# Local attention in a four-block kernel: exponentials normalised before the transposes, values as the stationary operand

## The chip, the cores and the metric

The kernel runs on one NeuronCore of one Trainium2 chip. The metric is the device time of one execution in microseconds (us), and less is better. The core has five engines with an in-order instruction stream each: TensorE (PE: matmuls, with their weight loads shown apart as PEld), VectorE (DVE), ScalarE (ACT), GpSimd (POOL) and SyncE (SP), which here only issues DMAs. They meet through semaphores.

## The reference, cut to what matters

The program computes four blocks one after another on x of shape (16, 256, 128), each with a residual and layer norms around it: a Nystrom attention, a stack of two layers of local attention and feed-forward, a causal attention and a mixture of experts. The change touches the local attention, which runs twice for each of the 16 sequences, with 8 heads of width 64:

```
sim = jnp.einsum('bhwid,bhwjd->bhwij', bq, bk)       # each query block of 64 sees its own and the previous 64 keys
sim = jnp.where(mask, -jnp.finfo(sim.dtype).max, sim)
attn = jax.nn.softmax(sim, axis=-1)
out = jnp.einsum('bhwij,bhwjd->bhwid', attn, bv)
...
x = x + o @ wo                                        # o: (b, n, 512)
```

## The kernel before, in words

Everything is float32. A matmul of float32 operands shows as two MATMUL instructions in the profile, each with its weight load; a transpose shows as one. A sequence is two tiles of 128 tokens.

First comes a pass that makes landmark kernels for all sequences, then the Nystrom attention (about 210 to 1450 us of the span), then, from about 1450 us, everything else ("the sequences"). Four lanes work at a time, each on its own sequence, so there are four periods of four sequences. Each lane has its own buffers and two banks of PSUM. For each engine a lane has a Python generator, and `interleave` writes the instruction streams in rounds: in each round every lane appends one step to every engine's stream, lane 0 first. A step ends at a `yield`. In the sequences the lanes start 6 rounds apart. All engines are in order, so a step of one lane that waits holds up the steps of the other lanes behind it.

The local attention of a lane (`pe_local`, `act_local`, `dve_local`, `pool_local`) takes 27 rounds. In the first nine PE projects queries, keys and values (L846), ACT copies (L931) and squares (L936) them, and POOL applies the rotary tables in rounds 1 to 7 (L1063, L1064, L1072, L1077) and norms the keys (L1094, then the memset L1098); the text calls this work of POOL "the ropes". PE turns queries and keys in rounds 6 and 8 (L853). Then a loop over four pairs of heads, `c`, takes four rounds a turn:

- round 0: PE scores (L883), DVE adds the band and takes row maxima (L816), then negates them (L1029)
- round 1: ACT exponentials, four of them (L976)
- round 2: PE six transposes (L892), ACT copies them out of PSUM in one instruction (L981)
- round 3: PE products of turned exponentials as weights with 65 columns of values, the last a column of ones that yields the sums (L900, L902), 12 MATMUL instructions; DVE reciprocal (L1036) and multiplication (L1038) into `o_rows`

After the loop PE turns `o_rows` by eight transposes (L908), ACT (L985) and DVE (L1042) copy the halves into `o_turn`, and PE multiplies by `wo` (L915). The feed-forward of the layer follows (8 rounds; L1129, L1136 on PE). The causal block of the same kernel (L1239, L1248, L1255) has a product with values as weights in four column tiles, L1255, and is not changed.

## Time and profile before

| what | value |
|---|---|
| runs of the kernel before | median 3099.88 us (3097.41 to 3100.36, 3 runs) |
| the profiled execution | 3098.02 us, of which the span is 3096.7 us |
| PE busy / ACT / DVE / POOL over the span | 2711.4 / 1945.4 / 1957.8 / 1266.3 us |
| mean granted clock of TensorE | 0.947 |

Busy time of PE is that of pipelined matmuls, whose records overlap; how fast a group goes is read from the distance between starts. Idle time of an engine is followed by what released it.

### The profile page before, as it was taken

The numbers are of one execution on the slowest core, as the hardware profiler recorded it, in microseconds if no ns is written. First come the engines' busy times: TensorE is split into PE (matmuls) and PEld (weight loads), VectorE is DVE, ScalarE is ACT, GpSimd is POOL, SyncE is SP. The second block draws the span as 40 slices with busy tenths as digits, with TensorE's granted clock in tenths as the row PEclk, the third lists the DMA queues.
The fourth block names the chain that finished last, engine by engine and source line by source line (L and its number), as shares of the span: only waits on it lengthen the run. The fifth ranks groups of instructions, "written<-read, shape, count | busy, mean of one in ns | idle before, by whom it ended". The sixth has DMA issues, their size and how long they took to land.

```text
span 3096.7 us, 58204 instructions
## 1 busy us (share of the span) xinstructions
PE 2711.4 (88%) x21827; PEld 2160.5 (70%) x21827; DVE 1957.8 (63%) x6285; ACT 1945.4 (63%) x4822; POOL 1266.3 (41%) x1316
## 2 busy tenths in 40 slices
PE   4769999999999999999889877998879988699886
PEld 2338888888888888888577644777547775476754
DVE  4336666666666666667666568565586656766655
ACT  4645555555545545554778776786768878578784
POOL 2434444444334443444845107561065710458100
PEclk9969999999999999999999988998989989799996
DMA  4220000000000000000000000000000000000000
GB/s 156 100 98 12 15 17 16 11 15 15 15 15 15 15 15 12 15 8 1 1 1 1 1 5 11 1 1 1 1 11 5 1 1 1 11 4 1 1 1 8
DMA packets 40922, 49.35 MB, mean 16 GB/s; under 512 B 4416, under 2 KB 35264, under 8 KB 40640
## 3 DMA queue, kind: packets, MB, share of 16 engines
q1 hardware_dynamic: 40640, 45.64, 4.4%
q8 instruction: 172, 2.82, 0.4%
q14 instruction: 110, 0.90, 0.1%
HBM read 26.75 MB, written 18.87 MB: 15 GB/s over the span
## 4 chain that ended last, share of the span: by engine, by line
PE 64%; ACT 14%; DVE 11%; issue 3%; POOL 2%; POOLq 0%; DVEq 0%
PE psum L485 10%; PE psum L490 10%; PE psum L846 4%; PE psum L900 3%; PE psum L1239 3%; ACT work L976 3%; ACT work L1282 2%; PE psum L1129 2%; PE psum L1248 2%; ACT work L1287 2%; PE psum L448 2%; PE psum L915 2%; PE psum L456 2%; PE psum L477 2%; PE psum L883 2%
## 5 line engine op out<-in xcount | busy, mean ns | idle before, releaser
L707 POOL TENSOR_TENSOR work<-work 128x544 f32<-128x544 f32 (+1 forms) x384 | 444.9, 1160 | 726.5 <-DVE work L638 679.8
L485 PE MATMUL psum<-work 128*128 128x136 f32 x3072 | 422.6, 281 | 20.1 <-DVE work L644 19.2
L490 PE MATMUL psum<-work 128*128 128x136 f32 x3072 | 429.9, 284 | 7.4 <-DVE work L638 7.4
L490 PEld LDWEIGHTS psum<-work 128*128 128x128 f32 x3072 | 381.0, 190 | 49.1 <-issue 38.3
L485 PEld LDWEIGHTS psum<-work 128*128 128x128 f32 x3072 | 382.5, 190 | 35.5 <-DVE work L644 24.6
L577 ACT ACTIVATE work<-work 128x544 f32<-128x544 f32 (+1 forms) x320 | 184.9, 589 | 329.5 <-DVE work L644 329.5
L638 DVE SCALAR_TENSOR_TENSOR work<-work,psum 128x544 f32<-128x544 f32 x384 | 276.5, 720 | 146.3 <-PE psum L485 144.8
L644 DVE SCALAR_TENSOR_TENSOR work<-psum,work 128x544 f32<-128x544 f32 x320 | 230.1, 722 | 139.2 <-PE psum L490 121.0
L846 PE MATMUL psum<-b_wqkv,feat 128*128 128x512 f32 x384 | 200.3, 647 | 46.3 <-ACT work L931 35.9
L816 DVE CUSTOM_DVE_ANT_0 work<-psum,c_bias 128x128 f32<-128x128 f32 (+1 forms) x512 | 152.0, 354 | 136.4 <-PE psum L1239 136.3
L976 ACT ACTIVATE work<-work,small 128x128 f32<-128x128 f32 (+1 forms) x512 | 222.1, 511 | 19.3 <-DVE small L1029 18.7
L1282 ACT ACTIVATE work<-work,small 128x128 f32<-128x128 f32 (+1 forms) x512 | 188.0, 443 | 7.6 <-DVE small L816 7.4
L900 PE MATMUL psum<-values,work 128*128 128x65 f32 x1024 | 160.9, 281 | 34.0 <-ACT work L981 33.8
L556 ACT ACTIVATE work<-psum,small 128x256 f32<-128x256 f32 x256 | 100.3, 474 | 138.3 <-DVE small L619 138.3
L1072 POOL TENSOR_TENSOR work<-work,b_rope 128x512 f32<-128x512 f32 x128 | 160.2, 1272 | 50.6 <-ACT k_turn L936 50.3
L900 PEld LDWEIGHTS psum<-values,work 128*128 128x128 f32 x1024 | 141.5, 198 | 56.4 <-ACT work L981 47.6
L816 DVE CUSTOM_DVE_ANT_0 work<-psum,b_band 128x128 f32<-128x128 f32 (+1 forms) x512 | 134.7, 319 | 67.5 <-PE psum L883 66.6
L585 ACT ACTIVATE work<-psum,small 128x128 f32<-128x128 f32 x512 | 139.6, 400 | 45.3 <-DVE small L661 45.3
L786 POOL TENSOR_TENSOR x<-x,stream 128x256 f32<-128x256 f32 x48 | 34.8, 726 | 309.1 <-DVE stream L755 309.1
L1077 POOL TENSOR_TENSOR work<-work 128x512 f32<-128x512 f32 x128 | 160.0, 1272 | 0.0
L1239 PE MATMUL psum<-k_turn,work 32*128 32x128 f32 (+1 forms) x1024 | 122.4, 361 | 30.3 <-ACT work L1287 29.8
L846 PEld LDWEIGHTS psum<-b_wqkv,feat 128*128 128x128 f32 x384 | 69.7, 201 | 110.1 <-issue 66.6
(230 smaller groups left out, 6228.9 us busy)
## 6 DMA issues: line engine op xcount, KB each, us to landing
kern<-k_turn SPq DMA_DIRECT2D x32, 512.0 KB, 2.6
k_turn<-kern SPq DMA_DIRECT2D x64, 256.0 KB, 2.8
stream<-in_x SPq DMA_DIRECT2D x4, 512.0 KB, 6.1
x<-in_x SPq DMA_DIRECT2D x16, 128.0 KB, 2.3
out<-stream SPq DMA_DIRECT2D x16, 128.0 KB, 1.9
b_wqkv<-in_b_wqkv SPq DMA_DIRECT2D x2, 768.0 KB, 5.2
f_w<-in_f_w SPq DMA_DIRECT2D x2, 341.0 KB, 6.1
b_rope<-in_b_rope SPq DMA_DIRECT2D x2, 256.0 KB, 4.7
```

What stands on the lines that cost most here:

```text
L485: mm = pe.matmul(out_of(j), st[:, j, 0:P], st[:, j, :], start=True, stop=True)
L490: mm = pe.matmul(out_of(j), diff[:, j, 0:P], diff[:, j, :], start=True, stop=True)
L577: act.activation(part[:, :, columns], st[:, :, columns], ACT.Copy, scale=3.375 * SIGMA / 2.75).then_inc(*did("act.part"))
L638: dve.scalar_tensor_tensor(out=pairs_of(diff), in0=pairs_of(st[:, :, :]), scalar=-3.5 * s, in1=two[:, :, 0:2 * MW], op0=ALU.mult, op1=ALU. ...
L644: dve.scalar_tensor_tensor(out=pairs_of(st[:, :, :]), in0=two[:, :, 0:2 * MW], scalar=-1.0 / (2.75 * s ** 2), in1=pairs_of(lin), op0=ALU.m ...
L707: pool.tensor_tensor(lin[:, :, columns], part[:, :, columns], diff[:, :, columns], ALU.subtract).then_inc(*did("pool.lin"))
L816: mark = dve.tensor_tensor_reduce(out=ex[:, lo:hi], in0=psum[:, 2 * lane + h, lo:hi], in1=bias[:, lo:hi], scale=1.0, scalar=LOWEST if op = ...
L846: pe.matmul(psum[:, 2 * lane + i, :], hT[:, i * P:(i + 1) * P], wqkv[layer][:, kind * INNER:(kind + 1) * INNER], start=True, stop=True).th ...
L900: mm = pe.matmul(out, et[:, h, i * P:(i + 1) * P], values[lane][:, 0, 2 * c + h, :], start=True, stop=(i == 0))
L976: mark = act.activation(ex[:, h, lo:hi], ex[:, h, lo:hi], ACT.Exp, bias=sm[:, 4 + 2 * h + i:5 + 2 * h + i], scale=eights[:, i:i + 1])
L1239: mm = pe.matmul(psum[:, 2 * lane + h, lo:hi], q_t[part_of, i * P:(i + 1) * P], k_turn[lane][part_of, 2 * (g // 2) + c, 0:hi - lo], start= ...
L1282: mark = act.activation(ex[:, h, lo:hi], ex[:, h, lo:hi], ACT.Exp, bias=sm[:, 4 + 2 * h + i:5 + 2 * h + i], scale=-1.0)
```

## The change

It does four things. The exponentials now also leave their row sums in `sm[:, 8:12]` (`accum_out`). DVE takes the reciprocals of those sums in round 2 of the turn, and POOL multiplies the exponentials by them (two instructions, for 128 and 192 columns of each of two heads) before PE turns them; this puts one more round into each turn of the loop, so that a turn has five. The product of values and exponentials is turned about: the values (128 x 64) are the weights, one head in each of two column tiles of 64, and the turned exponentials move (256 and 128 columns). Its result stands in PSUM as `wo` needs it, so a DVE copy of 256 columns replaces the multiplication, and the eight transposes, the two copies after the loop and one round there are gone. A local attention has 30 rounds in place of 27.

```diff
@@ pe_local, the loop over c
                 if c:
-                    pe.wait_ge(*at("dve.o"))
+                    pe.wait_ge(*at("dve.o_turn"))
...
                 yield
                 yield
+                yield
+                pe.wait_ge(*at("pool.normed"))
                 for h in range(2):
-                    pe.wait_ge(*at(f"act.exped{h}"))
                     for n in range(3):
                         mm = pe.transpose(psum[:, 2 * lane + h, n * P:(n + 1) * P], ex[:, h, n * P:(n + 1) * P], ident[:, :])
-                    mm.then_inc(*did(f"pe.turned{h}"))
+                mm.then_inc(*did("pe.turned"))
                 yield
                 pe.wait_ge(*at("act.et"))
-                for h in range(2):
-                    for i in range(TPS):
-                        out = b0[:, 65 * (2 * h + i):65 * (2 * h + i) + 65]
-                        mm = pe.matmul(out, et[:, h, i * P:(i + 1) * P], values[lane][:, 0, 2 * c + h, :], start=True, stop=(i == 0))
-                        if i:
-                            mm = pe.matmul(out, et[:, h, 2 * P:KEYS], values[lane][:, 1, 2 * c + h, :], start=False, stop=True)
+                for i in range(TPS):
+                    for h in range(2):
+                        mm = pe.matmul(b0[64 * h:64 * h + 64, i * P:SEQ], values[lane][:, i, 2 * c + h, 0:HD_B],
+                                       et[:, h, 2 * P * i:2 * P * i + SEQ - P * i], start=(i == 0), stop=(i == 1))
                 mm.then_inc(*did("pe.o"))
                 yield
-            pe.wait_ge(*at("dve.o"))
-            for i in range(TPS):
-                for c in range(4):
-                    mm = pe.transpose(psum[:, 2 * lane + i, c * P:(c + 1) * P], o_rows[:, i, c * P:(c + 1) * P], ident[:, :])
-                mm.then_inc(*did(f"pe.turned{i}"))
-            yield
-            pe.wait_ge(*at("act.o_turn"))
             pe.wait_ge(*at("dve.o_turn"))
@@ act_local
                         mark = act.activation(ex[:, h, lo:hi], ex[:, h, lo:hi], ACT.Exp, bias=sm[:, 4 + 2 * h + i:5 + 2 * h + i],
-                                              scale=eights[:, i:i + 1])
-                    mark.then_inc(*did(f"act.exped{h}"))
-                yield
-                act.wait_ge(*at("pe.turned1"))
+                                              scale=eights[:, i:i + 1], accum_out=sm[:, 8 + 2 * h + i:9 + 2 * h + i])
+                mark.then_inc(*did("act.exped"))
+                yield
+                yield
+                act.wait_ge(*at("pe.turned"))
                 act.activation(et, both(lane)[:, :, 0:KEYS], ACT.Copy).then_inc(*did("act.et"))
...
-            act.wait_ge(*at("pe.turned0"))
-            act.activation(o_turn[:, :, 0:P], quarters(psum[:, 2 * lane, :]), ACT.Copy).then_inc(*did("act.o_turn"))
-            yield
@@ dve_local
+                dve.wait_ge(*at("act.exped"))
+                dve.reciprocal(sm[:, 8:12], sm[:, 8:12]).then_inc(*did("dve.inv"))
+                yield
                 yield
                 dve.wait_ge(*at("pe.o"))
-                o = b0[:, 0:260].rearrange("p (h i e) -> p h i e", h=2, i=2)
-                dve.reciprocal(pair(8), o[:, :, :, HD_B]).then_inc(*did("dve.inv"))
-                dve.wait_ge(*at("dve.inv"))
-                dve.tensor_tensor(o_rows[:, :, c * P:(c + 1) * P].rearrange("p i (h d) -> p h i d", h=2), o[:, :, :, 0:HD_B],
-                                  bc(pair(8), HD_B), ALU.mult).then_inc(*did("dve.o"))
-                yield
-            dve.wait_ge(*at("pe.turned1"))
-            dve.tensor_copy(o_turn[:, :, P:SEQ], quarters(b1)).then_inc(*did("dve.o_turn"))
-            yield
+                dve.tensor_copy(o_turn[:, c, :], b0[:, 0:SEQ]).then_inc(*did("dve.o_turn"))
+                yield
@@ pool_local
-            for _ in range(4 * (HEADS_B // 2) + 2):
-                yield
+            for c in range(HEADS_B // 2):
+                yield
+                yield
+                pool.wait_ge(*at("dve.inv"))
+                inv = sm[:, 8:12].rearrange("p (h i) -> p h i", h=2)
+                for i, (lo, hi) in enumerate(SPANS_B):
+                    mark = pool.tensor_tensor(ex[:, :, lo:hi], ex[:, :, lo:hi], bc(inv[:, :, i], hi - lo), ALU.mult)
+                mark.then_inc(*did("pool.normed"))
+                yield
+                yield
+                yield
+            yield
```

On POOL, at a place where the ropes of one lane end and those of the next begin (third lane, layer 1 of the first four sequences), the stream before has nothing but ropes:

```order
L1063 TENSOR_TENSOR work<-work,b_rope 128x8x32
L1064 TENSOR_TENSOR work<-work,b_rope 128x8x32
L1072 TENSOR_TENSOR work<-work,b_rope 128x512 x2
L1077 TENSOR_TENSOR work<-work 128x512 x2
L1094 TENSOR_TENSOR work<-work,small 128x512 x2
L1098 MEMSET work 128x2x64
L1063 TENSOR_TENSOR work<-work,b_rope 128x8x32
```

The stream of the changed kernel at such a place (L1048, L1049, L1057, L1062, L1079 and L1083 are the same instructions as L1063, L1064, L1072, L1077, L1094 and L1098 before; L1093 are the two new ones):

```order
L1057 TENSOR_TENSOR work<-work,b_rope 128x512 x2
L1093 TENSOR_TENSOR work<-work,small 128x2x128
L1093 TENSOR_TENSOR work<-work,small 128x2x192
L1062 TENSOR_TENSOR work<-work 128x512 x2
L1093 TENSOR_TENSOR work<-work,small 128x2x128
L1093 TENSOR_TENSOR work<-work,small 128x2x192
L1048 TENSOR_TENSOR work<-work,b_rope 128x8x32
L1049 TENSOR_TENSOR work<-work,b_rope 128x8x32
```

Pairs of the new instructions now stand between the ropes of other lanes. Counted over the whole stream, between the memsets of the four lanes in one layer there stand 1, 2 and 3 such pairs, and from the last memset of a layer to the first of the next 10.

On PE, where several lanes are in the loop over pairs of heads, the stream before has two lanes' products side by side (L900 and L902 twice over each), since the lanes stand 6 rounds apart and a turn has 4:

```order
L892 MATMUL psum<-ident,work 128x128 x6
L883 MATMUL psum<-k_turn,q_turn 128x128 x2
L883 MATMUL psum<-k_turn,q_turn 128x192 x2
L892 MATMUL psum<-ident,work 128x128 x6
L900 MATMUL psum<-values,work 128x65 x2
L902 MATMUL psum<-values,work 128x65
L900 MATMUL psum<-values,work 128x65 x2
L902 MATMUL psum<-values,work 128x65
L900 MATMUL psum<-values,work 128x65 x2
L902 MATMUL psum<-values,work 128x65
```

The same kind of place in the changed kernel (L882 is L883 before; L899 is the new product):

```order
L892 MATMUL psum<-ident,work 128x128 x6
L1112 MATMUL psum<-ident,feat 128x128 x2
L882 MATMUL psum<-k_turn,q_turn 128x128 x2
L882 MATMUL psum<-k_turn,q_turn 128x192 x2
L899 MATMUL psum<-work,values 64x256 x2
L899 MATMUL psum<-work,values 64x128 x2
L882 MATMUL psum<-k_turn,q_turn 128x128 x2
L882 MATMUL psum<-k_turn,q_turn 128x192 x2
L892 MATMUL psum<-ident,work 128x128 x6
```

With five rounds a turn the lanes stand at different places of their turns, and each round holds one lane's scores, one lane's transposes and one lane's product.

## Rows read from the trace of the kernel before

**Rows 1.** The page: busy time, and the chain that ended last

```profile
PE 2711.4 (88%) x21827; PEld 2160.5 (70%) x21827; DVE 1957.8 (63%) x6285; ACT 1945.4 (63%) x4822; POOL 1266.3 (41%) x1316
...
PE 64%; ACT 14%; DVE 11%; issue 3%; POOL 2%; POOLq 0%; DVEq 0%
```

**Rows 2.** Busy time by stretch: local attention and feed-forward, second period

```profile
1870.00:2110.00 240.00, 211.10 (x1390) 160.91 (x1389) 162.24 (x582) 184.40 (x400) 152.55 (x166) 0.95 0.02 4
1905.00:1957.00 52.00, 45.05 (x300) 32.62 (x300) 39.23 (x132) 43.71 (x101) 47.88 (x52) 0.97 0.02 6
1957.00:1989.00 32.00, 30.88 (x249) 25.95 (x246) 18.83 (x96) 24.39 (x51) 1.61 (x4) 1.00 0.01 2
1989.00:2072.00 83.00, 77.82 (x487) 58.81 (x486) 48.91 (x159) 69.32 (x148) 71.63 (x77) 0.95 0.00 1
```

**Rows 3.** The chain by line: windows 1500:1700, 1890:2120, 2290:2520, 2690:2920

```profile
by line: PE psum L846 11.1%; ACT work L976 9.6%; PE psum L900 8.9%; PE psum L883 6.5%; PE psum L892 6.1%; PE psum L915 5.5%; PE psum L1129 5.5%; DVE c_bias L1507 4.5%; PE psum L853 4.3%; PE psum L902 4.2%; PE psum L908 2.6%; ACT work L981 2
by line: PE psum L846 12.6%; PE psum L900 9.8%; ACT work L976 8.6%; PE psum L883 6.2%; PE psum L1129 6.0%; PE psum L915 5.6%; PE psum L853 5.2%; PE psum L892 5.0%; PE psum L902 4.8%; PE psum L908 3.5%; ACT work L981 2.8%; PE psum L1136 2.6%
by line: PE psum L846 12.6%; ACT work L976 9.3%; PE psum L900 9.0%; PE psum L883 6.2%; PE psum L1129 6.0%; PE psum L915 5.6%; PE psum L892 5.0%; PE psum L853 4.4%; PE psum L902 4.4%; PE psum L1136 3.1%; PE psum L908 3.1%; ACT work L981 2.8%
by line: PE psum L846 12.0%; PE psum L900 9.7%; ACT work L976 9.3%; PE psum L1129 6.0%; PE psum L883 5.9%; PE psum L915 5.6%; PE psum L892 5.5%; PE psum L902 4.7%; PE psum L853 4.6%; PE psum L1136 3.1%; PE psum L908 3.1%; ACT work L981 2.8%
```

**Rows 4.** The chain in order: start, us, what; two lanes' products

```profile
2088.84 0.45 PE psum L900 x4
...
2090.18 0.23 PE psum L1123 x2
```

**Rows 5.** PE in order of time: the causal block's product in column tiles

```profile
2142.41 0.84 PE L1255 MATMUL psum<-work,c_values 128*9 128x256 f32 x16 [0.90 <-ACT work L1287]
2143.18 0.92 PE L1239 MATMUL psum<-k_turn,work 32*128 32x128 f32 x8
```

**Rows 6.** Weight loads in order of time, around scores in row tiles

```profile
1961.52 0.52 PEld L883 LDWEIGHTS psum<-k_turn,q_turn 64*128 64x128 f32 x8 [0.17 <-issue]
1962.27 0.64 PEld L892 LDWEIGHTS psum<-ident,work 128*128 128x128 f32 x6 [0.23 <-issue]
```

**Rows 7.** ACT in order of time; last a line's ns min/median/max

```profile
62.98 0.36 ACT L310 ACTIVATE work<-psum,small 128x128 f32<-128x128 f32 x1
...
63.32 0.36 ACT L310 ACTIVATE work<-psum,small 128x128 f32<-128x128 f32 x1
...
267.31 2.17 ACT L585 ACTIVATE work<-psum,small 128x128 f32<-128x128 f32 x8 [1.57 <-DVE small L661]
...
2059.98 3.40 ACT L976 ACTIVATE work<-work,small 128x128 f32<-128x128 f32 x8
...
L985 ACT ACTIVATE work<-psum x32: 578/597/599, 1552.7 to 2924.2; 128x512 f32<-128x512 f32 x32
```

**Rows 8.** Groups by shape on POOL: busy us, mean ns

```profile
L1094 POOL TENSOR_TENSOR work<-work,small 128x512 f32<-128x512 f32 x64 | 65.5, 1045 | 3.7 <-ACT small L945 3.7
L712 POOL TENSOR_TENSOR work<-q_turn,pick 128x256 f32<-128x256 f32 x64 | 39.2, 613 | 0.0
```

**Rows 9.** What POOL waited for, 1989 to 2072 us

```profile
POOL work L1072 <- ACT k_turn L936: 8.8, 8, 2.5
POOL work L1063 <- ACT work L931: 6.0, 3, 4.4
```

**Rows 10.** Groups by shape on DVE: busy us, mean ns

```profile
L1038 DVE TENSOR_TENSOR work<-psum,small 128x256 f32<-128x256 f32 x128 | 54.3, 424 | 4.4
L1042 DVE COPY work<-psum 128x512 f32<-128x512 f32 x32 | 22.1, 692 | 11.6 <-PE psum L908 11.4
L337 DVE RECIPROCAL small<-small 128x4 f32<-128x4 f32 x64 | 9.6, 169 | 37.0 <-ACT work L310 37.0
```

**Rows 11.** POOL in order of time: the memsets of neighbouring lanes

```profile
2033.16 0.21 POOL L1098 MEMSET work<- 128x128 f32 x1
...
2052.51 0.23 POOL L1098 MEMSET work<- 128x128 f32 x1
```

More of the change, by code:

```diff
@@ L827, in b_views @@
             ex, et = (work[lane][:, n, 0:2 * KEYS].rearrange("p (h k) -> p h k", h=2) for n in range(2))
-            o_rows = work[lane][:, 2, :].rearrange("p (i c) -> p i c", i=TPS)
-            o_turn = work[lane][:, 0, :].rearrange("p (c t) -> p c t", c=4)
-            return x_q, x_k, t2, squares, ex, et, o_rows, o_turn
+            o_turn = work[lane][:, 2, :].rearrange("p (c t) -> p c t", c=4)
+            return x_q, x_k, t2, squares, ex, et, o_turn
         def pe_local(lane, layer, here):
@@ L834, in pe_local @@
             hT = feats[lane]
-            x_q, x_k, t2, squares, ex, et, o_rows, o_turn = b_views(lane)
+            x_q, x_k, t2, squares, ex, et, o_turn = b_views(lane)
             b0 = psum[:, 2 * lane, :]
@@ L921, in act_local @@
             did, at = seq.of(lane)
-            x_q, x_k, t2, squares, ex, et, o_rows, o_turn = b_views(lane)
+            x_q, x_k, t2, squares, ex, et, o_turn = b_views(lane)
             sm = small[lane]
@@ L990, in dve_local @@
             did, at = seq.of(lane)
-            x_q, x_k, t2, squares, ex, et, o_rows, o_turn = b_views(lane)
+            x_q, x_k, t2, squares, ex, et, o_turn = b_views(lane)
             sm, b0, b1 = small[lane], psum[:, 2 * lane, :], psum[:, 2 * lane + 1, :]
@@ L1049, in pool_local @@
             did, at = seq.of(lane)
-            x_q, x_k, t2, squares, ex, et, o_rows, o_turn = b_views(lane)
+            x_q, x_k, t2, squares, ex, et, o_turn = b_views(lane)
             sm = small[lane]
```

## The prediction

> **What bounds the kernel now.** I read the page first. PE is busy for 88% of the span and carries 64% of the chain that ended last, ACT 14%, POOL 2% [rows 1]. All edits lie in the local attention, so I then read the stretches in which the lanes do it. One period has about 240 us of it: PE 211 us busy, ACT 184, DVE 162, POOL 153 [rows 2]. POOL looks idle for a third of it, but not evenly: while the ropes of the four lanes follow one another it is nearly solid, 47.9 of 52 us and 71.6 of 83 us, and between these stretches it does nothing (1.6 of 32 us) [rows 2]. The chain in the four periods is mostly PE: the product with the values (L900 and L902) has 13.1 to 14.6% of it, the transposes after the loop (L908) 2.6 to 3.5%, the exponentials (L976) 8.6 to 9.6% [rows 3]. Last I read single groups in order of time, for the distance between starts. So PE work taken away is worth something, and POOL is where new work can hurt.
>
> **The product, turned about.** Before, one lane's product holds PE for 1.34 us: the second lane's L900 starts at 2088.84 and the next group at 2090.18 [rows 4]. That is 12 instructions at 0.11 us, three for each head and tile times two. After, there are 8, moving 256 and 128 columns in two column tiles. No row of the local attention shows this, but the causal product moves the same columns (256, then 128) in four column tiles: 16 instructions, and the next group starts 0.77 us after its start [rows 5]. If two tiles overlap as four do, 0.77 is the new price. The bounds are 0.77 and 1.34 (tiles that don't overlap save nothing); I take the former, as the nearest row in form. PE's work falls by 0.57 us for each of 128 turns of the loop, 73 us in all. What counts is its part on the chain. The product is on it for 13.1% of 200 us and 14.6, 13.4 and 14.4% of 230 us [rows 3], 124 us; 0.57/1.34 of that is 53 us.
>
> A rule speaks against this. The Trainium skill, TensorEngine Tiling (Array Packing), Tiling Modes, Key Properties, says that a change of tiling mode drains TensorE, and the new product brings a change on either side. Rows near it: weight loads stand still for 0.17 us ahead of scores in row tiles and 0.23 us behind them [rows 6]. By the rule a product would cost 0.77 + 0.40 = 1.17 us and save 16 us of the chain in place of 53; by the causal row, in which the way out is already contained, it saves 53. It is the third rival's condition.
>
> **The end of the loop.** The eight transposes (L908) are on the chain for 2.6% of 200 us and 3.5, 3.1 and 3.1% of 230 us, 27.5 us [rows 3]; they go. With them go 32 DVE copies of 692 ns [rows 10] and 32 ACT copies of 597 ns, 19.1 us [rows 7], which run beside other work.
>
> So PE gives back at most 53 + 27.5 = 80 us.
>
> **DVE.** A reciprocal of 169 ns moves ahead of the transposes, and a copy of 256 columns replaces a multiplication of 424 ns. A copy of 512 columns takes 692 ns, the upper bound; I take the 424 ns of the row that also reads 256 columns from PSUM [rows 10], and so cost the exchange at nothing. The cover is that DVE is busy for 162 of 240 us [rows 2]; without it the bound is 128 x 0.17 = 22 us of reciprocals. Behind a reciprocal that waits for late exponentials stand the other lanes' maxima.
>
> **ACT.** Each exponential gets a read of the accumulator. In the first pass such pairs start 0.34 us apart (62.98, 63.32), and plain exponentials of the same 128 columns take (2.17 - 0.41)/7 = 0.25 us each: 0.09 us a read, 512 of them, 46 us [rows 7]. Less the copies of 19 us that is 27 us more work. The exponentials (eight in 3.40 us, the last ending some 0.5 us after its start: 0.41 us each, 210 us [rows 7]) are on the chain for 19 + 20 + 21 + 21 = 81 us, 39% [rows 3]. So I take 39% of 27 us, +10 us. Bounds: 0, if the read fits beside the slower pace of exponentials from SBUF (0.41 against 0.25 us), and 46 us, if ACT binds throughout.
>
> **POOL.** Two instructions a turn, 256 and 384 elements a partition. With one small broadcast operand 512 elements take 1.04 us and 256 take 0.61 us [rows 8], so 384 take 0.82 us between them, and a turn 1.4 us: 128 turns, 183 us. By the order of the program, between the first ropes and the last memset of a stretch there stand 6 turns in layer 0 (1 + 2 + 3) and 8 in layer 1 (two more of lanes still in layer 0). Hence POOL's work:
>
> - short stretch (the second half of layer 0's ropes; the first turn falls near its start): 47.9 + 6 x 1.4 = 56.3 us in a stretch of 52 us.
> - long stretch: 71.6 + 8 x 1.4 = 82.8 us in one of 83 us [rows 2].
>
> What POOL waited for there was ACT's squares and copies, 14.8 us in the long stretch [rows 9]; its idle time is 11.4 us there and 4.1 us in the short one [rows 2]. Some of it will go, as ACT gets ahead while POOL is behind; I take half. The stretches become 58 and 88.5 us, 12 us a period longer, 48 us over four. Bounds: all idle time goes, 4.3 us a period, 17 us; none goes, 19 us a period, 78 us. In these stretches PE's saving is lost, because POOL sets the end. They hold 17 of a period's 32 turns and 3 of its 8 groups of L908, so of the 80 us there are left 15/32 of 53 and 5/8 of 27.5, 42 us.
>
> In the rest of a period the 18 remaining turns' POOL work of 25 us has 105 us to lie in, and is hidden there but for its latency.
>
> **The rounds.** A local attention has 30 rounds in place of 27, so 24 more over four periods (2 layers each). Rounds hold other lanes' work, and an emptier round costs only what its chain of hand-overs leaves uncovered. Against it, two lanes' exponentials no longer stand in one round: now eight of them run for 3.4 us with nothing between [rows 7]. I take +9 us, 0.4 us a round; bounds -15 and +30.
>
> **The sum.** -42 (PE outside the rope stretches) + 48 (POOL in them) + 10 (ACT) + 9 (rounds) = +25 us on the profiled execution's 3098.0 us, so 3123; the median of the runs shown is 1.9 us above that, and I give 3125 us. Differences under 0.2% (6 us) are about what a measurement of this kernel cannot tell from no change.
>
> **The rivals.**
>
> 1. *POOL fits in, PE's gain is kept.* The ropes of the queries are ready two rounds before PE wants them, and POOL idles for a third of the period [rows 2]; if the pairs slip into that slack, the sum is -80 + 10 + 9 = -61, 3039 us; with half of POOL's 48 us and half of PE's lost 38 us it is 3039 + 43 = 3082. Against it stands that the keys' ropes have no slack, and 82.8 us of work in 83. It decides where POOL keeps under the stretch's length. Chance 0.32, the band 3035 to 3090. This is the one on the other side.
> 2. *It cancels*: the bounds' lower ends for POOL (17) with ACT and rounds gives -42 + 17 + 10 + 9 = -6. Within 6 us of before: 0.12.
> 3. *The column tiles give less*: drained on either side, or not overlapping. Of the 42 us the product brings 25; if nothing of it is left, the time is 3150, and if only the 0.17 us of 0.57 of a drained product, 3125 + 18 = 3143. Chance 0.08. The rule named above would act in this way.
> 4. *A wait takes the place of the one removed in every turn*: PE's transposes wait for exponentials, then reciprocal, then POOL, and other lanes' steps stand behind them. If the 72 turns outside the rope stretches also expose 1.4 + 0.2 us each, 115 us are added: 3240 us. Against it: a whole round, over 3 us, was put between. Chance 0.08; a part of it would be likelier than the whole.
>
> My forecast, slower by 0.3 to 2%, has 0.40. The chances for the three outcomes: faster 0.34 (rival 1 and the forecast's lower bounds), same 0.12, slower 0.54. The range must take in both sides: 3045 to 3185 us; the forecast's own is 3110 to 3160.
>
> **What would show it.** Right: the new pairs on POOL take about 1.4 us; POOL is over 95% busy from the first ropes of a layer to the last memset; memsets of neighbouring lanes, now 19.4 us apart [rows 11], stand 21 to 25 us apart; PE waits for POOL at the transposes and at the turned keys inside these stretches and hardly outside; the new product takes about 0.77 us; the exponentials are some 0.09 us apart more. The first step wrong would be a POOL row far from 1.4 us, or PE's waits at the transposes spread evenly over the period. The forecast is wrong on the other side if the memsets keep their distance and the stretches between shrink.

## The result and the profile after

The changed kernel takes 3221.85 us (median of 4 runs, 3212.79 to 3223.74), the kernel before 3098.64 us beside it: a ratio of 1.0392, 95% interval 1.0371 to 1.0413. It is 3.9% slower. 3125 us was forecast, in a range of 3045 to 3185 us.

The page of the changed kernel, busy time and the chain, answers to [rows 1]:

```profile
PE 2682.3 (83%) x21059; PEld 2057.4 (64%) x21059; DVE 1988.5 (62%) x6253; ACT 1972.9 (61%) x5302; POOL 1441.4 (45%) x1572
...
PE 57%; ACT 13%; DVE 13%; POOL 6%; issue 4%; POOLq 0%; DVEq 0%
```

PE has less work and far less of the chain (57% for 64%); POOL has 6% for 2%. The table below answers to [rows 2], but with stretches cut at memsets of the second period, first layer 0's ropes, then what lies between, layer 1's ropes, and the rest up to the next period. The columns are the stretch, its length in us, the busy time of PE, PEld, DVE, ACT and POOL, PE's granted clock, the DMA share and GB/s. First the changed kernel, then the one before:

```profile
1933.50:2006.10 72.60, 52.53 (x276) 31.39 (x274) 50.97 (x166) 50.64 (x141) 64.47 (x74) 0.84 0.03 8
2006.10:2065.00 58.90, 49.01 (x325) 35.17 (x326) 28.81 (x124) 44.53 (x122) 33.52 (x44) 0.91 0.00 1
2065.00:2131.50 66.50, 51.85 (x304) 34.02 (x303) 42.84 (x112) 50.27 (x125) 61.32 (x71) 0.94 0.00 1
2131.50:2360.50 229.00, 179.52 (x1321) 125.55 (x1322) 138.58 (x677) 159.76 (x403) 51.52 (x61) 0.85 0.01 3
```

```profile
1895.30:1956.90 61.60, 51.27 (x327) 35.68 (x325) 48.25 (x163) 49.84 (x112) 56.38 (x62) 0.97 0.03 10
1956.90:2009.70 52.80, 49.41 (x366) 40.24 (x365) 29.25 (x127) 42.19 (x89) 19.77 (x23) 0.99 0.00 1
2009.70:2072.40 62.70, 59.79 (x371) 44.94 (x371) 38.54 (x129) 51.72 (x111) 53.57 (x59) 0.94 0.00 1
2072.40:2294.80 222.40, 181.68 (x1360) 132.58 (x1359) 139.03 (x667) 154.82 (x359) 37.52 (x39) 0.88 0.01 3
```

The period grew by 27.5 us. The rope stretches have 18 rounds in both kernels and grew by 11.0 and 3.8 us. The two others have three rounds more each (17 to 20 and 73 to 76, counted in the program) and grew by 6.1 and 6.6 us, 2.1 us an added round, though PE has less to do there. TensorE's granted clock in the first stretch is 0.84, where it was 0.97; PE is busy for 52.53 of 72.60 us of it, before for 51.27 of 61.60 (72% and 83%). What the clock alone cost is not told apart here.

Three things came as forecast. The timeline of the changed kernel, one lane's product and what PE starts next, the pair on POOL, and an exponential behind its read, answers to [rows 4, 7, 8]:

```profile
2010.23 0.19 ACT L967 ACTIVATION_READ_ACCUMULATOR work<-work,small 128x1 f32 x1
...
2010.32 0.48 ACT L967 ACTIVATE work<-work,small 128x128 f32<-128x128 f32 x1
...
2011.72 1.40 POOL L1093 TENSOR_TENSOR work<-work,small 128x256 f32<-128x256 f32 x2 [2.57 <-DVE small L1023]
...
2012.99 0.87 PE L899 MATMUL psum<-work,values 128*64 128x256 f32 x8
...
2013.79 0.64 PEld L892 LDWEIGHTS psum<-ident,work 128*128 128x128 f32 x6 [0.17 <-issue]
2013.79 0.87 PE L892 MATMUL psum<-ident,work 128*128 128x128 f32 x6
```

The product holds PE for 2013.79 - 2012.99 = 0.80 us (1.34 before, 0.77 forecast). The read takes the next exponential 0.09 us further. The pair takes 1.40 us. The memsets, POOL in order of time, answer to [rows 11]; they are 24.4 and 20.2 us apart in this layer:

```profile
2065.00 0.21 POOL L1083 MEMSET work<- 128x128 f32 x1
2089.38 0.21 POOL L1083 MEMSET work<- 128x128 f32 x1
2109.54 0.22 POOL L1083 MEMSET work<- 128x128 f32 x1
```

What POOL, ACT, DVE and PE wait for over the span, and last what PE waits for in the last stretch of the table (2131.5 to 2360.5), the columns being us in total, times, longest:

```profile
POOL work L1093 <- DVE small L1023: 166.6, 77, 11.5
ACT work L973 <- PE psum L892: 130.0, 99, 3.9
PE psum L892 <- POOL work L1093: 87.9, 48, 6.6
DVE work L1027 <- PE psum L899: 76.0, 72, 6.4
PE psum L882 <- DVE work L1027: 58.2, 29, 8.2
...
PE psum L892 <- POOL work L1093: 8.4, 3, 4.2
```

PE's new wait for POOL is there in the rope stretches (7.0 and 3.2 us in this period), but as much of it stands outside them (2.6 and 8.4 us), where it was to be hidden. PE also waits 58.2 us at the scores for DVE's copy of the lane's last product (L1027). In the kernel before, the wait at this place was small:

```profile
PE psum L883 <- DVE work L1038: 4.1, 4, 1.0
```

And something that the forecast had no term for. DVE's negation of the maxima (L1018, L1029 before) has the same two operands in SBUF as before, 128x4, yet its group grew from 52.7 to 95.1 us. The group (busy us, mean ns; the mean was 412 before), and one instance beside POOL, from the timeline:

```profile
L1018 DVE SCALAR_TENSOR_TENSOR small<-small 128x4 f32<-128x4 f32 x128 | 95.1, 743 | 4.4
```

```profile
2124.66 2.49 POOL L1057 TENSOR_TENSOR work<-work,b_rope 128x512 f32<-128x512 f32 x2
...
2125.03 6.59 DVE L1018 SCALAR_TENSOR_TENSOR small<-small 128x4 f32<-128x4 f32 x1
```

Another instance, at 2010.45, takes 0.17 us. Here POOL works without a gap from 2124.66 on, two instructions each of L1057, L1062 and L1079, until the memset at 2131.54; DVE's instruction ends at 2131.61. Six of the 128 take 6.6 to 7.25 us and four 2.5 us; before, none took over 1.16 us. All ten end within 0.12 us of the start of one of POOL's memsets (L1083). Behind such an instruction in DVE's queue stand the copies, maxima and reciprocals of the other lanes, and on ACT the exponentials wait for these maxima.

### The profile page after: what moved, and what is told of

Read it like the earlier page. It is cut to its first block, busy times and chain, and to the rows that moved or that the text cites. A ratio compares the mean times of both kernels' runs of the same rounds, so it can differ in the third digit from the quotient of the medians.

```text
span 3221.2 us, 57340 instructions
## 1 busy us (share of the span) xinstructions
PE 2682.3 (83%) x21059; PEld 2057.4 (64%) x21059; DVE 1988.5 (62%) x6253; ACT 1972.9 (61%) x5302; POOL 1441.4 (45%) x1572
## 4 chain that ended last, share of the span: by engine, by line
PE 57%; ACT 13%; DVE 13%; POOL 6%; issue 4%; POOLq 0%; DVEq 0%
PE psum L485 10%; PE psum L490 9%; PE psum L892 3%; PE psum L1235 3%; ACT work L967 2%; PE psum L899 2%; ACT work L1278 2%; PE psum L845 2%; PE psum L1125 2%; PE psum L1244 2%; ACT work L1283 2%; PE psum L448 2%; PE psum L456 2%; PE psum L477 2%; PE psum L882 2%
## 5 line engine op out<-in xcount | busy, mean ns | idle before, releaser
L967 ACT ACTIVATE work<-work,small 128x128 f32<-128x128 f32 (+1 forms) x512 | 259.0, 509 | 37.1 <-DVE small L1018 36.9
L845 PE MATMUL psum<-b_wqkv,feat 128*128 128x512 f32 x384 | 215.6, 690 | 74.6 <-ACT work L922 47.1
L1093 POOL TENSOR_TENSOR work<-work,small 128x256 f32<-128x256 f32 (+1 forms) x256 | 179.6, 723 | 166.8 <-DVE small L1023 166.6
L892 PE MATMUL psum<-ident,work 128*128 128x128 f32 x768 | 135.6, 323 | 88.3 <-POOL work L1093 87.9
L1278 ACT ACTIVATE work<-work,small 128x128 f32<-128x128 f32 (+1 forms) x512 | 187.9, 443 | 4.6 <-DVE small L816 4.5
L892 PEld LDWEIGHTS psum<-ident,work 128*128 128x128 f32 x768 | 103.0, 165 | 127.1 <-POOL work L1093 109.5
L973 ACT ACTIVATE work<-psum 128x768 f32<-128x768 f32 x128 | 103.4, 808 | 130.4 <-PE psum L892 130.0
L1057 POOL TENSOR_TENSOR work<-work,b_rope 128x512 f32<-128x512 f32 x128 | 160.1, 1272 | 24.8 <-ACT k_turn L927 24.6
L882 PE MATMUL psum<-k_turn,q_turn 64*128 64x128 f32 (+1 forms) x1024 | 113.8, 344 | 60.6 <-DVE work L1027 58.2
```

The costliest lines, as they stand in the source:

```text
L845: pe.matmul(psum[:, 2 * lane + i, :], hT[:, i * P:(i + 1) * P], wqkv[layer][:, kind * INNER:(kind + 1) * INNER], start=True, stop=True).th ...
L892: mm = pe.transpose(psum[:, 2 * lane + h, n * P:(n + 1) * P], ex[:, h, n * P:(n + 1) * P], ident[:, :])
L967: mark = act.activation(ex[:, h, lo:hi], ex[:, h, lo:hi], ACT.Exp, bias=sm[:, 4 + 2 * h + i:5 + 2 * h + i], scale=eights[:, i:i + 1], accu ...
L1093: mark = pool.tensor_tensor(ex[:, :, lo:hi], ex[:, :, lo:hi], bc(inv[:, :, i], hi - lo), ALU.mult)
L1278: mark = act.activation(ex[:, h, lo:hi], ex[:, h, lo:hi], ACT.Exp, bias=sm[:, 4 + 2 * h + i:5 + 2 * h + i], scale=-1.0)
```

## The experiments

Ratios are to the kernel before, run beside it on the same chip, with 95% intervals. Those up to e14 take the change apart. A step between two of them is a difference of two ratios and is uncertain by 0.3 to 0.4%, 10 to 13 us. e2, e13, e3, e5 and e6 leave the division out, so their output is not that of the reference.

**e1_after_one_input.** The negation as four instructions of one column, with one tensor operand in SBUF and a scalar for each partition.

```diff
-                dve.scalar_tensor_tensor(out=pair(4), in0=pair(0), scalar=-1.0, in1=eights, op0=ALU.mult,
-                                         op1=ALU.mult).then_inc(*did("dve.negated"))
+                for h in range(2):
+                    for i in range(TPS):
+                        k = 2 * h + i
+                        mark = dve.tensor_scalar(sm[:, 4 + k:5 + k], sm[:, k:k + 1], eights[:, h, i:i + 1], -1.0, ALU.mult, ALU.mult)
+                mark.then_inc(*did("dve.negated"))
```

> The changed kernel, with the negation of the maxima (before L1029, after L1018) written as four instructions of one SBUF tensor input each (one column, the eights as per-partition scalar) in place of one with two SBUF tensor inputs. In the changed kernel that instruction has a mean of 743 ns and lasts up to 7.25 us, ending where a gapless run of POOL instructions ends; it stands on the chain for some 78 us. If the DVE instruction is held off by POOL, these stalls go and the time falls by 30 to 80 us, to 3140 to 3190 us. If the long durations only show that something else was late (POOL's ropes), the time stays within 10 us of 3222.

1.0295 (1.0259 to 1.0331), 0.97% less than the changed kernel. At this line no hold-off is left. The line's view of this kernel, then of the changed one (columns: ns min/median/max, first and last start):

```profile
L1021 DVE TENSOR_SCALAR small<-small x512: 202/205/216, 1503.9 to 3017.8; 128x1 f32<-128x1 f32 x171
```

```profile
L1018 DVE SCALAR_TENSOR_TENSOR small<-small x128: 162/212/7254, 1504.5 to 3041.1; 128x4 f32<-128x4 f32 x128
```

PE's wait for DVE at the scores is half of the changed kernel's 58.2 us:

```profile
PE psum L882 <- DVE work L1030: 30.5, 24, 8.6
```

**e4_before_one_input.** The same edit in the kernel before.

```diff
-                dve.scalar_tensor_tensor(out=pair(4), in0=pair(0), scalar=-1.0, in1=eights, op0=ALU.mult,
-                                         op1=ALU.mult).then_inc(*did("dve.negated"))
...
+                        mark = dve.tensor_scalar(sm[:, 4 + k:5 + k], sm[:, k:k + 1], eights[:, h, i:i + 1], -1.0, ALU.mult, ALU.mult)
```

> The kernel before with only the negation written as four instructions with one SBUF tensor input. There it has a mean of 412 ns against a minimum of 162, 32 us over 128 of them, 26 of them near 1 us. If POOL holds it off, 5 to 25 us come back (3075 to 3095 us); four instructions in place of one cost up to 0.3 us each turn on DVE, hidden. Rival: no change, or slower by up to 10 us.

1.0016 (0.9996 to 1.0036): worth nothing there. So DVE's negation being held off beside POOL costs about 30 us (17 to 43), and only in the changed kernel.

**e2_after_no_mult.** The changed kernel without POOL's multiplications.

```diff
-                pe.wait_ge(*at("pool.normed"))
+                pe.wait_ge(*at("dve.inv"))
...
-                    mark = pool.tensor_tensor(ex[:, :, lo:hi], ex[:, :, lo:hi], bc(inv[:, :, i], hi - lo), ALU.mult)
...
```

> The changed kernel without POOL's two multiplications a turn; PE waits for the reciprocal instead, the five rounds stay. (The division is left out, so the output is not that of the reference.) Theory that POOL is the cause, by its load in the rope stretches and by its hand-over between exponentials and transposes: nearly all of the 123 us come back, 3070 to 3110 us. Rival, the extra rounds are the cause: 3180 to 3210 us remain.

1.0095 (1.0062 to 1.0128): the multiplications cost 2.97%, 92 us. The second period has 63.5, 57.2, 63.5 and 223.7 us between the same memsets: all four are still longer than before, by 0.8 to 4.4 us. Against the changed kernel the rope stretches are shorter by 9.1 and 3.0 us, the two others by 1.7 and 5.3 us. Both expectations missed: neither nearly all nor nearly nothing came back.

**e13_pool_load_only.** POOL does its work into a spare buffer, and PE's transposes do not wait for it. Two looser waits for POOL stay: PE's behind the loop, and DVE's before it overwrites the exponentials in the next turn.

```diff
-                pe.wait_ge(*at("pool.normed"))
+                pe.wait_ge(*at("dve.inv"))
...
+            pe.wait_ge(*at("pool.normed"))
...
+                if c:
+                    dve.wait_ge(*at("pool.normed"))
...
-                    mark = pool.tensor_tensor(ex[:, :, lo:hi], ex[:, :, lo:hi], bc(inv[:, :, i], hi - lo), ALU.mult)
+                    mark = pool.tensor_tensor(spare[lane][:, :, (0, 128)[i]:(128, 320)[i]], ex[:, :, lo:hi], bc(inv[:, :, i], hi - lo), ALU.mult)
```

> The changed kernel in which POOL writes its products into a spare buffer, PE waits for the reciprocals alone, and DVE waits for POOL only before it overwrites the exponentials in the next turn (the division is thus left out of the result). POOL carries the same load as in the changed kernel (ratio 1.039); without the multiplications it was 1.0095. If the cost is POOL's load in the rope stretches and DVE held off by it: 1.03 to 1.04. If it is the hand-over between exponentials and transposes: 1.01 to 1.02.

1.0351 (1.0314 to 1.0388): 2.56% of the 2.97% comes with POOL being busy (the ropes behind it, DVE held off, the two waits that stayed). What is left for PE's wait at the transposes, 0.41%, is no more than the uncertainty of the difference.

**e3_no_mult_4_rounds.** As e2, with four rounds a turn (on ACT, DVE and POOL a `yield` goes too). The cut is shown against e2.

```diff
-                yield
-                pe.wait_ge(*at("dve.inv"))
+                pe.wait_ge(*at("act.exped"))
```

> As the kernel without POOL's multiplications, but with four rounds a turn as before, PE waiting for the exponentials. (The division is left out.) This is the change's PE part alone with the row sums on ACT: the prediction put it at -80 us for PE and +10 for ACT, about 3030 us. Against the one with five rounds it gives the price of the rounds: 9 us by the prediction, -15 to +30 by its bounds. If instead it is near 3095, PE's saving was worth nothing where it lies.

1.0001 (0.9979 to 1.0024): here the fifth round costs 0.94%, 29 us, although PE now waits more for the exponentials. The expectation's second number came, its reading did not hold: PE's saving is worth something (e6) and is used up by the sums. PE's wait for the exponentials here, then in e6 below, then in the kernel before:

```profile
PE psum L891 <- ACT work L966: 76.5, 56, 4.4
```

```profile
PE psum L891 <- ACT work L966: 42.8, 35, 3.2
```

```profile
PE psum L892 <- ACT work L976: 18.3, 25, 7.6
```

**e5_no_sums_4_rounds.** As e3, without row sums and reciprocals.

```diff
-                                              scale=eights[:, i:i + 1], accum_out=sm[:, 8 + 2 * h + i:9 + 2 * h + i])
+                                              scale=eights[:, i:i + 1])
...
-                dve.reciprocal(sm[:, 8:12], sm[:, 8:12]).then_inc(*did("dve.inv"))
```

> The changed kernel without the division, with four rounds a turn, and now also without the row sums (no reads of the accumulator, no reciprocals; the division is left out of the result). The one with the sums stood at a ratio of 1.000 to the kernel before. If ACT's 512 reads (about 46 us of work) took away PE's saving, this one is 20 to 45 us faster, ratio 0.986 to 0.994. If what took it away is that PE now waits once for both heads' exponentials, it stays at 0.996 to 1.000.

0.9899 (0.9872 to 0.9927): the sums cost 1.02%, 32 us.

**e6_no_sums_by_head.** As e5, with a signal of ACT and a wait of PE for each head's exponentials as before. What is left of the change is the turned product and the end of the loop.

```diff
-                pe.wait_ge(*at("act.exped"))
                 for h in range(2):
+                    pe.wait_ge(*at(f"act.exped{h}"))
```

> As the kernel without division and sums with four rounds, but ACT signals after each head's exponentials and PE waits for each head before its three transposes, as the kernel before does. This is the turned-about product and the missing end of the loop alone (the division is left out). The prediction's PE term: up to -80 us, ratio 0.975. If the single wait is what costs, it is 15 to 50 us faster than the kernel with the single wait; if not, the two are within 5 us.

0.9873 (0.9843 to 0.9904): this part alone gains 1.27%, 39 us. The single wait costs 0.26%, within the uncertainty of both.

**e8_before_one_wait.** The kernel before, with the single wait.

```diff
+                pe.wait_ge(*at("act.exped1"))
                 for h in range(2):
-                    pe.wait_ge(*at(f"act.exped{h}"))
```

> The kernel before with PE waiting for both heads' exponentials ahead of the transposes in place of each head's. If the finer wait hides half of the exponentials, this costs 20 to 60 us (ratio 1.007 to 1.02), since now the first three transposes run beside the second head's exponentials; if PE is mostly late anyway, under 6 us.

0.9971 (0.9952 to 0.9990): on the kernel before it costs nothing, and gains a little. It is the fastest version here that computes everything.

**e10_division_on_dve.** The changed kernel, the division on DVE in place of POOL.

```diff
-                pe.wait_ge(*at("pool.normed"))
+                pe.wait_ge(*at("dve.normed"))
...
+                        mark = dve.tensor_scalar(ex[:, h, lo:hi], ex[:, h, lo:hi], sm[:, 8 + 2 * h + i:9 + 2 * h + i], None, ALU.mult)
...
-                mark = pool.tensor_tensor(ex[:, :, lo:hi], ex[:, :, lo:hi], bc(inv[:, :, i], hi - lo), ALU.mult)
```

> The changed kernel, five rounds a turn, with the division by DVE (four instructions with the reciprocal as per-partition scalar) in place of POOL's two. POOL's multiplications cost 2.97% of the changed kernel's 3.9%. If they cost by loading POOL in the rope stretches and through DVE waiting for POOL, most of it comes back: ratio 1.015 to 1.025. If any work between exponentials and transposes costs as much, it stays at 1.03 to 1.045.

1.0374 (1.0344 to 1.0404), not to be told from the changed kernel. DVE's group took POOL's place in front of PE, and DVE is busy for 2115.9 us where it was 1988.5; whether the place of the work or the load on DVE costs the time is not told apart:

```profile
L1027 DVE TENSOR_SCALAR work<-work,small 128x128 f32<-128x128 f32 (+1 forms) x512 | 228.8, 510 | 4.5
L892 PE MATMUL psum<-ident,work 128*128 128x128 f32 x768 | 133.5, 319 | 101.9 <-DVE work L1027 101.9
```

**e14_sums_by_ones.** As e6, with the division behind the product: a second product with ones as weights gives each row's sum where the result stands; DVE takes 256 reciprocals a partition and multiplies.

```diff
+                mm = pe.matmul(b0[64 * h:64 * h + 64, SEQ + i * P:2 * SEQ], ones[:, 0:HD_B], et[:, h, 2 * P * i:2 * P * i + SEQ - P * i],
+                               start=(i == 0), stop=(i == 1))
...
-                dve.tensor_copy(o_turn[:, c, :], b0[:, 0:SEQ]).then_inc(*did("dve.o_turn"))
+                dve.reciprocal(o_turn[:, c, :], b0[:, SEQ:2 * SEQ]).then_inc(*did("dve.inv"))
+                dve.wait_ge(*at("dve.inv"))
+                dve.tensor_tensor(o_turn[:, c, :], b0[:, 0:SEQ], o_turn[:, c, :], ALU.mult).then_inc(*did("dve.o_turn"))
```

> The turned-about product in column tiles, with four rounds a turn and a wait for each head as before, no row sums on ACT and nothing between exponentials and transposes. The sums come from a second product of the same form with a block of ones as weights, which leaves them on the same partitions as the result; DVE takes reciprocals and multiplies on the way to o_turn. Without the division this stood at 0.987. The second product gives PE back about 0.65 us a turn (83 us of work) and DVE gets 0.25 us a turn more. If PE's work and the end of the loop count as they did (39 us for 73 + 28 us of PE work), some 30 us are lost again: ratio 0.993 to 1.002.

1.0252 (1.0219 to 1.0284), slower than expected (0.993 to 1.002). Spread over 256 columns, the reciprocal became long, and PE waits for DVE at the scores for 56.3 us:

```profile
L1026 DVE RECIPROCAL work<-psum 128x256 f32<-128x256 f32 x128 | 224.1, 1751 | 72.8 <-PE psum L902 72.5
```

```profile
PE psum L882 <- DVE work L1028: 56.3, 45, 9.4
```

The others are about the rounds, on the kernel before. **e7_before_5_rounds** adds an empty one to each turn, on each engine:

```diff
+                yield
```

> The kernel before with one empty round a turn at the same place as in the change (ahead of the transposes). The price of the rounds alone. By the prediction +9 us (-15 to +30). By the pair of runs with and without it on the changed kernel, +29 us (ratio 1.009). Since here two lanes' exponentials no longer stand in one round while PE has its old product, it could also be faster by up to 15 us.

1.0254 (1.0222 to 1.0287), 79 us for 24 rounds, 3.3 us each, more than any of the numbers expected.

**e15_3_rounds_after_loop** puts the same 24 rounds behind the loop, so that the loops of the lanes in one layer stand to each other as before. The work of one layer shifts by three rounds against that of the next:

```diff
-            yield
+            yield from idle(4)
```

> The kernel before with three empty rounds behind the loop of each local attention: the same 30 rounds as in the change, but a turn keeps its four rounds and lanes 6 apart still meet in pairs. If the number of rounds is what costs, 50 to 80 us, ratio 1.015 to 1.026, as with the round in the turn. If the meeting was what the extra round destroyed: under 1.008.

1.0180 (1.0140 to 1.0221), 54 us, 2.3 us a round. The cost isn't even: in the second period layer 1's rope stretch is shorter than before (57.0 for 62.7 us), the three others are longer.

**e11_before_7_apart** adds none to a local attention (only three at the end of the program), and starts the lanes 7 rounds apart in place of 6, so that in a loop of four rounds each lane stands at another place:

```diff
-            yield from idle(lane)
+            yield from idle(2 * lane)
```

> The kernel before, four rounds a turn, with the lanes 7 rounds apart in place of 6, so that no two lanes stand at the same step of their turns. If the extra round cost 79 us because lanes no longer meet in pairs, this costs 30 to 80 us as well (ratio 1.01 to 1.025). If it is the number of rounds, only the 3 rounds at the end come on top, about 10 us, and less or more work per round by chance: ratio 0.995 to 1.007.

1.0424 (1.0402 to 1.0446). Both expectations missed. The second period: ropes 83.5 and 77.1 us, between 45.0 us, rest 226.7 us. The rope stretches now hold 21 rounds in place of 18, the one between them 14 in place of 17 and the rest 70 in place of 73, so a period has as many rounds as before and takes 432.2 us in place of 399.5.

**e12_5_rounds_5_apart** is e7 with lanes 5 apart, so that all four stand at the same place:

```diff
-            yield from idle(lane)
```

> The kernel before with the extra round, and the lanes 5 rounds apart, so that all four stand at the same step of their turns. If meeting is what helps, this is 30 us or more faster than the same kernel with lanes 6 apart (1.025): ratio under 1.016. If rounds are what costs, it stays at 1.02 to 1.03.

1.0688 (1.0667 to 1.0709), beyond both expectations.

**e9_before_3_rounds** takes one round out of each turn (exponentials follow scores in the same round), on each engine; with lanes 6 apart, again all four stand at the same place:

```diff
-                yield
```

> The kernel before with three rounds a turn: the exponentials stand in the round of the scores and maxima, and one empty round of PE goes. One round more a turn cost 2.5%, 79 us for 24 rounds. If each round costs what a round lasts, because something in it is always waited for, 24 rounds fewer give 20 to 80 us back (ratio 0.975 to 0.993). Rival: the cost came from the lanes no longer meeting in the same step; with three rounds a turn and lanes 6 apart all four meet, and ACT's exponentials of up to three lanes stand in one round: then it could be anything from 0.98 to slower, 1.02, by the exponentials' latency in the same round (1.64 us behind 1.6 us of maxima).

1.0985 (1.0967 to 1.1003): the slowest, with the fewest rounds, and beyond both expectations. It changes two things at once, the meeting of all four lanes and exponentials that follow their scores without a round between.

**e16_before_26_rounds** takes one round out ahead of the loop, between the turns of queries and keys, on each engine:

```diff
-            yield
```

> The kernel before with one round fewer ahead of each loop over the sequence: the turns of q and k stand in consecutive rounds, so that a local attention has 26 rounds instead of 27, 8 fewer in the program; every instruction stays. If a round costs by its number, as the three empty rounds behind each loop did at 2.3 us each, the time falls by about 18 us: ratio 0.992 to 0.997. The rival: the round that is removed held the slack that POOL needs for the key's norm and rotary embedding, and without it the matrix engine waits for them there; then nothing is gained or up to 20 us are lost, ratio 0.999 to 1.006.

1.0066 (1.0051 to 1.0081). In the second period the stretches without ropes are shorter (50.3 for 52.8 us, 218.4 for 222.4), those with ropes longer (71.8 for 61.6, 66.4 for 62.7). Waits, of this kernel and then of before:

```profile
POOL work L1060 <- ACT work L930: 137.2, 39, 12.8
PE psum L891 <- ACT work L974: 50.3, 34, 7.7
PE psum L853 <- POOL work L1090: 28.6, 27, 3.1
```

```profile
POOL work L1063 <- ACT work L931: 71.7, 23, 12.8
PE psum L853 <- POOL work L1094: 0.2, 1, 0.2
```

PE now waits 28.6 us for the normed keys, before 0.2 us: the round was the slack, as the rival of the expectation had it. PE's wait for the exponentials grew too, from 18.3 us (shown at e3) to 50.3 us.

**e17_26_rounds_one_wait** adds e8's single wait:

```diff
+                pe.wait_ge(*at("act.exped1"))
                 for h in range(2):
-                    pe.wait_ge(*at(f"act.exped{h}"))
```

> The same with 26 rounds, and the matrix engine waits once for the exponentials of both heads, as in the kernel that had only this edit (ratio 0.9971). If the two savings add, the ratio is 0.989 to 0.994; if both take up the same slack of the scalar engine, it is that of the better one, 0.993 to 0.997.

1.0126 (1.0107 to 1.0144): worse than e16, and both expectations missed. An edit that gains 0.3% in one order of work loses 0.6% in another.

## Why the forecast was wrong, step by step

From the kernel before over e6, e5, e3 and e2 to the changed kernel, each step can be set beside the forecast's term for it. The measured steps add up to the whole by their making; each is uncertain by 10 to 13 us, and the order matters (the fifth round costs 29 us there, 79 us on the kernel before, e7).

| step | forecast, us | measured, us |
|---|---|---|
| product turned about and end of the loop (e6) | -80 | -39 |
| single wait for the exponentials (e5) | no term | +8 |
| row sums and reciprocals (e3) | +10 | +32 |
| fifth round (e2) | +9 | +29 |
| POOL's multiplications (changed kernel) | +86 | +92 |
| sum | +25 | +122 |

The forecast's +86 is its +48 for longer rope stretches and the 38 us of PE's 80 that it took as lost there. So the step that failed most is the PE term, with 41 us; ACT's term with 22 us and that of the rounds with 20 us follow, and the single wait had none.

By place the picture is as clear. In the two kernels' traces, between the same memsets of all four periods, the rope stretches grew by 53 us, where 46 to 48 were forecast. Everything else from the first memset to the end grew by 70 us, where the forecast had -42 + 10 + 9 = -23 us. It was outside the rope stretches that the forecast went wrong.

- **The product and the end of the loop, failed in size**: the price was right (0.80 us for 0.77), the gain not. 80 us were forecast where POOL's new work is absent; e6 measures 39. The share of the chain that the removed work had was twice what its removal gave. In e6 the rope stretches of layer 0 take 246 us over the four periods, as before (245), and the stretches behind layer 1's ropes in the first three periods 660 us for 661; only the ropes of layer 1 (234 for 246) and what lies between the two (205 for 223) got shorter. Part of the gain went into PE's wait for the exponentials, 42.8 us for 18.3. (The forecast also counts the turns in the rope stretches in two ways, 17 of 32 for PE and 14 for POOL; with 14 the -42 would be -47.)
- **The drained product of the third rival**, 1.17 us, did not come: PE's next group starts 0.80 us after the product, a stop of 0.17 us in its weight loads included. The Trainium skill, TensorEngine Tiling (Array Packing), Key Properties, says that a change of tiling mode drains TensorE; that stop is all that this trace shows of it.
- **POOL, near in sum, wrong in its parts**: 92 us for 86. The 1.4 us a pair was right, and so, nearly, was the growth of the rope stretches (11.0 and 3.8 us in the second period, where 6 and 5.5 were forecast). But the whole term was to lie in these stretches. Between e2 and the changed kernel they differ by 37 us over the four periods, and the rest by 42. One part was missing, the hold-off of DVE: 0.97%, about 30 us (e1), with PE's wait for DVE at the scores of 58.2 us as one way into the time (30.5 us in e1). That the sum came near all the same is luck. The hand-over to PE, 0.41% (e13), cannot be told from nothing. POOL was 89 and 92% busy, not over 95%. The memsets at 24.4, 20.2 and 22.0 us are no sign for the forecast's 21 to 25 us: before they were 23.4, 19.4 and 19.9 us apart in the same stretch, and the forecast had read only the middle one.
- **The rule behind the hold-off.** The Trainium skill, SBUF — State Buffer, "SBUF: two separate sides", says that a DVE instruction with two inputs in SBUF and a GpSimd one that reads SBUF exclude each other, and that the later one waits for the whole instruction of the other. The trace agrees that DVE waits, and differs on how long: 6.59 us, through six of POOL's instructions of 1.0 to 1.3 us each, up to the memset, which reads nothing. In the kernel before, the longest is 1.16 us, no more than one such instruction.
- **ACT, +10 us, failed in size**: 32 us (e3 less e5), though the read is 0.09 us as read in the first pass: 512 of them are 46 us, and with the reciprocals 32 of it show, where 39% of it would be 18. The 39% that the exponentials had of the chain was no measure of it; the forecast also took off 19 us of copies, which belong to e6's part.
- **The rounds, +9 us, failed in size**: 0.4 us each was chosen, on the ground that rounds hold other lanes' work. 24 of them measure 29 us (e2 less e3), 54 (e15) and 79 us (e7), the last two beyond the upper bound of 30. In the changed kernel's own windows it is 2.1 us a round.
- **The rivals.** The forecast's direction holds. Rival 1, POOL fits in, is out (e13: POOL's load without PE's wait for it loses 2.56%), and so is rival 2, that it cancels. Rival 3 is out by 0.80 us. Rival 4, a wait in every turn outside the rope stretches at 3240 us, is near in time and wrong in cause: PE waits for POOL 48 times in the whole span, where it wanted 72 outside the rope stretches alone, and the hand-over at the transposes costs 13 us, give or take as much.
- **TensorE's clock stays open.** The forecast had no term for it. The same 21059 PE instructions are busy for 2627.5 us in e6, 2657.6 in e2 and 2682.3 in the changed kernel, and its mean granted clock over the profiled run is 0.929 in the changed kernel for 0.947 before. So part of the steps above may be a slower PE. How much, and how much of that lies on the chain, no run here shows.

What a round costs is settled only in part. Empty rounds cost 2.3 us each behind the loop (e15) and 3.3 us within it (e7), but both add the same number of rounds and both shift work of one lane or layer against another, so that the cost goes by their number is not shown. That fewer rounds are faster did not hold in either case tried: e9 loses 9.85% and e16 0.66%. Where the lanes stand to each other matters as much: one round more between lanes costs 4.24% (e11), and all four at the same place 6.88% (e12), against 2.54% for the same rounds of e7. Which engine's order makes a meeting of two lanes good and of four bad wasn't tried by itself, nor why DVE gets in between two of POOL's instructions in some places and not in others. Eight of the ten long ones stand at the same two places of the four periods, in layer 1's ropes.

## What to carry to other kernels

In streams written in rounds over in-order engines, an added round is not priced by what stands in it: take the measured length of a round as the upper estimate (3.0 to 3.5 us in the kernel before, of which 1.2 to 3.3 showed), and expect fewer rounds to lose when they take slack from a chain of hand-overs. The share that a group has of the chain is not what its removal gives; here it gave half. When a forecast's terms are checked against runs, take the same order on both sides: the multiplications were 86 us of the forecast, not the 48 of its line for POOL. When work goes to POOL, look at every small DVE instruction with two SBUF operands that falls into a gapless run of POOL's; four one-operand instructions can be cheaper than one.

## What the hardware showed that was not expected

- A DVE instruction of 128x4 with both operands in SBUF, 0.17 us alone, lasts up to 7.25 us beside a gapless run of seven POOL instructions, and ends at the memset behind them. The form with one tensor operand takes 202 to 216 ns for one column, wherever it stands.
- A DVE reciprocal of 256 elements a partition from PSUM takes 1751 ns, a copy of the same 256 columns 419 ns; one of 4 elements takes 166 ns. Reciprocals are to be taken of sums before they are spread.
- DVE multiplies 128 and 192 columns by one scalar a partition in 510 ns on average in SBUF (e10; the median is 314 ns, the longest 1343 ns). Four of them by the mean (2.04 us) are slower than POOL's pair (1.40 us), by the median (1.26 us) not.
